# Attention logits made with slots on partitions, weights read from PSUM, flags a stage ahead

### Which function is being tuned?

```python
# first attention (8 heads)
e = jax.nn.leaky_relu(eh[src] + ee + et[dst], negative_slope=NEG_SLOPE)
e_max = jax.ops.segment_max(e, dst, num_segments=N)
ex = jnp.exp(e - e_max[dst])
denom = jax.ops.segment_sum(ex, dst, num_segments=N)
a = ex / denom[dst]
msg = ft[src] * a[:, :, None]
rst = jax.ops.segment_sum(msg, dst, num_segments=N)

# third attention (4 heads, a self loop at every node, no edge term)
e = jax.nn.leaky_relu(a_src[src] + a_dst[dst], NEG_SLOPE)
m = jax.ops.segment_max(e, dst, num_segments=N)
e = jnp.exp(e - m[dst])
denom = jax.ops.segment_sum(e, dst, num_segments=N)
alpha = e / denom[dst]
out = jax.ops.segment_sum(alpha[:, :, None] * h[src], dst, num_segments=N)
```

### What was edited?

Both attentions: a step's logits are made with slots on the partitions (the one-hot matrix is the stationary operand, 8 columns of `et` move); the source heads are added by VectorE (`join`) instead of by a TensorE pass through ScalarE's copy, the leaky step follows on VectorE, and one transpose a chunk (`lay`) brings (step, head) onto the partitions, into the upper part of the PSUM bank, where the scans read it. The copies into `slid` and ScalarE's `bring` and `scale` are gone. The exponential is also written to a PSUM bank `ps_w`, from which the weighing reads it. To make room, `ps_a` has three banks instead of four and `ps_n` shares `ps_c`'s bank. In the first attention the flags are loaded during the stage ahead and reduced between the stages.

```diff
-                    rows[:, b * Q:(b + 1) * Q, 0:D].rearrange("p j (h d) -> p j h d", h=H),
-                    wts[:, c % 2, (m % Q) * Q:(m % Q + 1) * Q, 0:H].unsqueeze(3).broadcast_to([P, Q, H, D // H]),
+                    rows[:, b * Q:(b + 1) * Q, 0:D].rearrange("p j (h d) -> p j h d", h=H),
+                    ps_w[:, c % 2, (m % Q) * Q * H:(m % Q + 1) * Q * H].rearrange("p (j h) -> p j h", h=H).unsqueeze(3).broadcast_to([P, Q, H, D // H]),
...
-                    a.activation(wts[:, c % 2, :, 0:H], ps_c[:, 0:P].rearrange("p (r h) -> p r h", h=H), ACT.Exp).then_inc(raised, 1)
+                    a.activation(ps_w[:, c % 2, 0:P], ps_c[:, 0:P], ACT.Exp).then_inc(raised, 1)
+                    a.activation(wts[:, c % 2, :, 0:H], ps_c[:, 0:P].rearrange("p (r h) -> p r h", h=H), ACT.Exp)
...
-                def leak(c):
-                    dve.wait_ge(closed, c + 1)
-                    dve.wait_ge(scaled, c + 1)
-                    v.tensor_tensor(lt[:, c % 2, :], ps_l[:, c % 2, 0:P], fifth[:], ALU.max).then_inc(leaked, 1)
+                def join(c):
+                    for n in range(c * Q, c * Q + Q):
+                        dve.wait_ge(got[n % R], 64 * (n // R) + 64)
+                    dve.wait_ge(joined, (c + 1) * Q)
+                    dve.wait_ge(laid, c)
+                    at = (c * Q) % R * Q
+                    v.tensor_tensor(flat[:], rows[:, at:at + CS, D:D + H], ps_l[:, c % 2, 0:P].rearrange("p (r h) -> p r h", h=H), ALU.add
+                                    ).then_inc(headed, 1)
+                    dve.wait_ge(headed, c + 1)
+                    v.scalar_tensor_tensor(flat[:], flat[:], 0.2, flat[:], ALU.mult, ALU.max).then_inc(leaked, 1)
...
-                    t.matmul(into, slid[:, n % 2, j, (15 - r) * H:(15 - r) * H + P],
-                             sel_t[:, n % 3, j, :], start=r == 0, stop=False)
-                    if j % 2:
-                        ins = t.matmul(into, wide[:, (15 - r) * H:(15 - r) * H + P], att[:, n % Q, j // 2, :], start=False, stop=False)
+                    if j % 2 == 0:
+                        t.matmul(ps_l[:, (n // Q) % 2, r * H:(r + 2) * H], att[:, n % Q, j // 2, :], we, start=True, stop=False)
+                    ins = t.matmul(into, sel_t[:, n % 3, j, :], et[:, ds(tile, 1), :].rearrange("p a c -> p (a c)"), start=False, stop=j % 2 == 1)
...
-                def close(c):
-                    pe.wait_ge(brought, c + 1)
-                    t.matmul(ps_l[:, c % 2, 0:P], heads[:].rearrange("p r h -> p (r h)"), g.ident[:], start=False, stop=True).then_inc(closed, 1)
+                def lay(c):
+                    pe.wait_ge(leaked, c + 1)
+                    if c >= 2:
+                        pe.wait_ge(lowered, 2 * (c - 1))
+                    t.transpose(lt[:, c % 2, :], flat[:].rearrange("p r h -> p (r h)"), g.ident[:]).then_inc(laid, 1)
...
-                    if k >= 4:
-                        pe.wait_ge(added, k - 3)
-                    t.matmul(ps_a[:, k % 4, 0:C], sel[:, m % 2, j, :], msg[:, m % 2, j, :], start=True, stop=True).then_inc(summed, 1)
+                    if k >= 3:
+                        pe.wait_ge(added, k - 2)
+                    t.matmul(ps_a[:, k % 3, 0:C], sel[:, m % 2, j, :], msg[:, m % 2, j, :], start=True, stop=True).then_inc(summed, 1)
...
                 node_rows(nc, g, [g.x], [(g.ins["L0_gnn_W_fc"], 0, 0)], D + 16, None, [(0, D + 8, ft, g.tab8), (D + 8, D + 16, et, None)], ln=True,
-                          heads=(8, [g.ins["L0_gnn_attn_h"], g.ins["L0_gnn_attn_t"]], 1), pairs=pairs)
+                          heads=(8, [g.ins["L0_gnn_attn_h"], g.ins["L0_gnn_attn_t"]], 1), pairs=pairs,
+                          early=[(cuts[r * 8:(r + 1) * 8, side, :, :].rearrange("p c l -> p (c l)"), g.cut_steps[side, r].partition_broadcast(8), cuts_in)
+                                 for side in range(2) for r in range(W)], after=(g.reordered, 32))
...
+                [("v", lambda v, side=side: v.tensor_reduce(raw[:, side, :], cuts[:, side, :, :], AX_X, ALU.min)) for side in range(2)] +
...
```

More of the change, by code:

```diff
@@ L466, in node_rows @@
 def node_rows(nc, g, srcs, w_drams, cols, bias, sinks, ln=False, xn=None, xt=None, relu_add=None, heads=None, puts=(0, 0), early=(), feed=None,
-              pairs=None, route=None, then=None):
+              pairs=None, route=None, then=None, after=None):
     S = len(srcs)
@@ L551, in _ @@
                     route.load(sp)
+                if after is not None:
+                    sp.wait_ge(*after)
                 for to, of, landed in early:
@@ L807, in edge_attend @@
         ps_l = ps("ps_l", [P, 2, 512])
-        ps_a = ps("ps_a", [P, 4, 512])
+        lt = ps_l[:, :, P:2 * P]
+        ps_a = ps("ps_a", [P, 3, 512])
         ps_c = ps("ps_c", [P, 512])
-        ps_n = ps("ps_n", [P, 512])
+        ps_n = ps_c
+        ps_w = ps("ps_w", [P, 2, 512])
         columns = Columns(nc, ph, g)
@@ L813, in edge_attend @@
         locs_in, att_in = ([sem(f"{n}{b}") for b in range(Q)] for n in ("locs_in", "att_in"))
[L814 to L817, removed]
+        ready, cleared, spread, placed = (sem(x) for x in ("ready", "cleared", "spread", "placed"))
+        away_set, picked, far_set, sel_set, extra_set, raised = (sem(x) for x in (
+            "away_set", "picked", "far_set", "sel_set", "extra_set", "raised"))
+        flags_out = sem("flags_out")
         line_in = [sem(f"line_in{b}") for b in range(2)]
-        blank, slotted, brought = sem("blank"), sem("slotted"), sem("brought")
-        joined, closed, lined, begun, flipped, summed = (sem(x) for x in ("joined", "closed", "lined", "begun", "flipped", "summed"))
+        joined, headed, laid, lined, begun, flipped, summed = (sem(x) for x in ("joined", "headed", "laid", "lined", "begun", "flipped", "summed"))
         leaked, peaked, carried, own, lowered, weighed, added, rescaled = (sem(x) for x in (
@@ L853, in load @@
                                      g.ins["attr_t"][ds(steps[j], 1), :, :].rearrange("a e l -> (a e) l")).then_inc(att_in[b], 16)
[L855 to L861, removed]
                 flags = g.flag_steps.rearrange("(s c r) -> s c r", s=2, r=CS)
-                sp.wait_ge(flagged, 2)
                 with nc.allow_non_contiguous_dma("one number a step"):
@@ L866, in _ @@
                         sp.dma_start(flags[side].rearrange("c r -> r c"), through[0:P:H, side, :]).then_inc(flags_out, 16)
+                for n in range(Q):
+                    load(n)
                 for n in range(Q, NG + 1):
@@ L914, in widen @@
                     a.activation(msg[:, m % 2, :, D:C], wts[:, (m // Q) % 2, (m % Q) * Q:(m % Q + 1) * Q, :], ACT.Copy).then_inc(extra_set, 1)
[L916 to L928, removed]
                 def exponents(c):
@@ L959, in _ @@
                             exponents(i // Q - 1)
[L960 to L963, removed]
                     if 0 <= m + 1 < NG:
@@ L990, in add @@
                     to = acc[:, ds(tile, 1), 0:C].rearrange("p a c -> p (a c)")
[L991 to L999, removed]
-                def leak(c):
-                    dve.wait_ge(closed, c + 1)
-                    dve.wait_ge(scaled, c + 1)
-                    v.tensor_tensor(lt[:, c % 2, :], ps_l[:, c % 2, 0:P], fifth[:], ALU.max).then_inc(leaked, 1)
+                    v.tensor_tensor(to, to, ps_a[:, k % 3, 0:C], ALU.add).then_inc(added, 1)
+                def join(c):
[8 more added lines that the diff above has]
+                    v.scalar_tensor_tensor(flat[:], flat[:], 0.2, flat[:], ALU.mult, ALU.max).then_inc(leaked, 1)
                 def peak(c, side):
-                    dve.wait_ge(leaked, c + 1)
+                    dve.wait_ge(laid, c + 1)
                     if side == 0:
@@ L1017, in carry @@
                     before, now = over[:, (c + 1) % 2, :, :], over[:, c % 2, :, :]
-                    flat = lambda a: a.rearrange("a h r -> a (h r)")
-                    o.then(v.tensor_tensor_scan(flat(back[:])[:, ::-1], line[:, c % 2, 1, ::-1], ps_n[0:1, 2 * P - 1:P - 1:-1], -BIG, ALU.add, ALU.max))
+                    by_row = lambda a: a.rearrange("a h r -> a (h r)")
+                    o.then(v.tensor_tensor_scan(by_row(back[:])[:, ::-1], line[:, c % 2, 1, ::-1], ps_n[0:1, 2 * P - 1:P - 1:-1], -BIG, ALU.add, ALU.max))
                     o.link(v.scalar_tensor_tensor(ends, before[:, :, CS - 1], raw[0:1, 0, c:c + 1], ends, ALU.add, ALU.max))
-                    o.link(v.tensor_tensor_scan(flat(now), line[:, c % 2, 0, :], ps_n[0:1, 0:P], -BIG, ALU.add, ALU.max))
+                    o.link(v.tensor_tensor_scan(by_row(now), line[:, c % 2, 0, :], ps_n[0:1, 0:P], -BIG, ALU.add, ALU.max))
                 def give(c):
@@ L1062, in _ @@
                 o.then(v.memset(over[:], -BIG))
-                o.then(v.memset(given[:], -BIG))
-                o.then(v.tensor_scalar(edge[:, 0:1], g.pidx[:], float(H), -BIG, ALU.is_lt, ALU.mult))
```

(94 more changed lines are left out.)

58 lines of the change are left out of this document (14 added, 44 removed).

### What did one profiled run look like?

One profiled execution on the slowest core, in us unless ns is written; L12 is line 12 of the kernel. 1 busy time (PEld: TensorE's weight loads), 2 busy tenths in 40 slices (PEclk: granted clock), 3 DMA queues, 4 the chain that ended last, 5 costly groups with the idle time before them and its releaser, 6 DMA issues. The chain is left out here.

```text
span 5423.2 us, 79876 instructions
## 1 busy us (share of the span) xinstructions
PE 4224.1 (78%) x21683; PEld 3272.7 (60%) x21684; DVE 3191.2 (59%) x9914; ACT 1901.8 (35%) x4799; POOL 2885.1 (53%) x2834
## 2 busy tenths in 40 slices
PE   2577758999878888999969477774668887788788
PEld 2465646777456665776759355553546776676655
DVE  5688876784468884223432478888355554455563
ACT  1366633333157772100024266652312222122231
POOL 1577747775577761000042477772447776677601
PEclk9699978999989999999879789895889998899988
DMA  3777740000377774675746444442648886788600
GB/s 93 184 228 231 227 115 10 1 1 1 88 231 236 235 230 152 208 241 174 236 158 212 122 128 125 123 117 76 189 137 254 263 262 212 235 266 265 217 16 30
DMA packets 583653, 885.12 MB, mean 163 GB/s; under 512 B 96404, under 2 KB 413262, under 8 KB 583146
## 3 DMA queue, kind: packets, MB, share of 16 engines
q1 hardware_dynamic: 324489, 374.96, 23.7%
q0 software_dynamic: 136576, 360.43, 23.6%
q10 hardware_dynamic: 122208, 145.38, 7.4%
HBM read 679.10 MB, written 201.11 MB: 162 GB/s over the span
## 5 line engine op out<-in xcount | busy, mean ns | idle before, releaser
L3025 POOL DMA_INDIRECT max_rows<-tab,src_r x784 | 741.3, 946 | 284.0 <-issue 228.2
L399 POOL DMA_INDIRECT counts<-put_n,put_at x400 | 498.4, 1246 | 239.5 <-issue 178.7
L3122 DVE TENSOR_TENSOR_SCAN run<-same,run,ps_t 128x256 f32<-128x256 bf16 x392 | 271.4, 734 | 469.8 <-PE ps_t L3067 469.8
L3067 PE MATMUL ps_t<-ident,max_rows 128*128 128x128 f32 x3136 | 420.4, 291 | 157.5 <-DMA max_rows<-tab,src_r 157.4
L1249 POOL DMA_INDIRECT edge_rows<-tab,src_a x416 | 438.7, 1055 | 148.5 <-issue 126.4
L836 POOL DMA_INDIRECT edge_rows<-tab,src_a x416 | 421.6, 1014 | 161.8 <-issue 124.6
L3067 PEld LDWEIGHTS ps_t<-ident,max_rows 128*128 128x128 f32 x3136 | 389.5, 202 | 186.2 <-DMA max_rows<-tab,src_r 185.6
L3102 ACT ACTIVATE back<-ps_b 128x512 f32<-128x512 f32 x392 | 212.8, 595 | 805.1 <-PE ps_b L3079 805.1
L1623 POOL DMA_INDIRECT pair_rows<-tab_kv,src_a x416 | 401.8, 966 | 155.8 <-issue 118.8
L1960 PE MATMUL ps_a<-side,blocks 128*128 128x512 f32 x1950 | 460.4, 392 | 0.8 <-PE ps_a L1960 0.6
L1960 PEld LDWEIGHTS ps_a<-side,blocks 128*128 128x128 f32 x1950 | 366.1, 188 | 83.1 <-issue 3.1
(11 more groups left out here) (556 smaller groups left out, 9808.1 us busy)
## 6 DMA issues: line engine op xcount, KB each, us to landing
blocks<-counts SPq DMA_DIRECT2D x390, 320.0 KB
seg_rows<-back ACTq DMA_DIRECT2D x196, 512.0 KB, 5.3
counts<-zeros ACTq DMA_DIRECT2D x130, 320.0 KB
locs<-loc_slots SPq DMA_DIRECT2D x312, 128.0 KB, 3.1
wf<-in_L_ffn_W SPq DMA_DIRECT2D x57, 512.0 KB, 3.6
att<-in_attr_g SPq DMA_DIRECT2D x196, 128.0 KB
same<-same_rows SPq DMA_DIRECT2D x196, 128.0 KB, 3.9
xs<-counts SPq DMA_DIRECT2D x114, 129.0 KB, 3.4
```

The lines of the kernel that those rows point to most:

```text
L399: nc.gpsimd.indirect_dma_start(out=g.counts, out_offset=bass.IndirectOffsetOnAxis(ap=g.put_at[:, j:j + 1], axis=0), in_=g.put_n[:, j:j + 1 ...
L3025: nc.gpsimd.indirect_dma_start(out=rows[:, b * Q + j, :], out_offset=None, in_=table, in_offset=bass.IndirectOffsetOnAxis(ap=g.src_r[:, n ...
L3067: ins = t.matmul(ps_t[:, n % R, h, at:at + P], rows[:, b * Q + 2 * h + j, c * P:(c + 1) * P], g.ident[:], start=False, stop=c == KD - 1 an ...
L3122: v.tensor_tensor_scan(run[:, b, c, 0:HG], same[:, b, 0:HG], ps_t[:, n % R, 0, c * HG:(c + 1) * HG], run[:, (b - 1) % Q, c, GP - 1:GP], AL ...
```

### How long did it take before?

| | |
|---|---|
| median of 3 runs | 5421.04 us (5417.92 to 5421.34) |
| the profiled execution | 5425.01 us, span 5423.2 us |
| busy, share of the span | TensorE 78%, VectorE 59%, ScalarE 35%, GpSimd 53% |
| gathers of the first attention (L836) | start 124.0 to 706.0 us |
| gathers of the third attention (L1249) | start 3094.1 to 3658.3 us |
| first attention, 271 to 407 us | 103 gathers, 208 matmul instructions `ps_l<-sel_t,slid` (43.0 us), 104 copies `slid<-et` (14.9 us) |

### Did it help?

The edit cost 5.4% of the run time.

The changed kernel takes 5710.76 us, median of 4 runs (5706.11 to 5718.52), beside 5419.48 us (5410.56 to 5421.34) for the one before on the same chip: ratio 1.0543, 95% interval 1.0526 to 1.056. It is about 291 us slower. The profiled execution has a span of 5716.7 us.

A forecast was written before the change was run, and what follows sets the result against it. The prediction took GpSimd's queue of 416 gathers to bound both attentions. Savings of 22, 40 and 25 us, less about 8 us, made 79 us; with some lost at the stages' ends it said 5347 us, range 5300 to 5402 us.

The forecast's parts named there:

- The cheaper logits are off the path, as TensorE has slack.: Both attentions: cheaper logits and dropped copies gain nothing, as TensorE was busy for 103 and VectorE for 113 of 136 us.
- The clock falls and TensorE sets the pace: Both attentions: less TensorE work lowers its clock; 6.0 us a group instead of about 5.35, so 5556 us; slower 0.06.
- Gathers are stretched by a VectorE instruction with two SBUF operands, and an operand in PSUM frees them.: Both attentions: gathers starting during the weighting multiply lengthen, one to 1.66 us from 0.95; weights in PSUM remove most stretching.
- GpSimd's queue sets the pace, so unstretched gathers give 22 us in the first attention and 40 in the third.: Both attentions: 416 gathers each set the pace; at 0.96 us each, 22 us saved in the first, 40 in the third.
- One accumulator bank less is harmless, as VectorE keeps slack.: Both attentions: one accumulator bank less tightens the additions, but VectorE keeps slack; no time was counted for it.
- Early flags give back 25 us of GpSimd's waiting at the start of the first attention, for 8 us in the open.: First attention: 25 of 37 us waiting return, as VectorE no longer stands for flags; moved reductions cost about 8 us.

### Why was the prediction wrong?

The main cause of the measured outcome is TensorE's clock. The change makes the logits by matmuls that move 8 or 16 columns instead of 128, and with those the granted clock stayed at 0.50 (1.2 GHz) through the first attention and at 0.50 to 0.54 through the third, where it had been 0.97 and about 0.9. At that clock a sum takes 1.23 us instead of 0.61, a group of four steps in the first attention 7.16 us instead of about 5.3, and TensorE sets the pace of both stages: it is busy for 131 of 136 us in the first and 124 in the third, and the gathers wait for the weighting. The first attention ends 159.8 us later, and the third adds 130.7 us, 290.5 of the 293.5 us by which the spans differ. With useless 128-column matmuls added, one for each step, the clock was 1.00 and the kernel took 5418.11 us instead of 5710.76. With them in the first 40 of 104 groups only, the clock fell back right after them, and it took 5612.18 us. With the wide logits put back, as many matmuls as the narrow ones, and everything else of the change kept, it took 5419.83 us at a clock of 0.96. With the narrow logits, but weights and banks as before, it took 5662.07 us at 0.51.

Point by point:

- *The cheaper logits are off the path, as TensorE has slack.* This step failed, and it decided the outcome. TensorE had slack only at the full clock, 103 of 136 us busy. With the wide logit passes it had that clock, with the narrow ones it had half. At half the clock the sums alone need 4 x 1.23 = 4.9 us a group, and too little is left for the rest within the old 5.3 us.
- *The clock falls and TensorE sets the pace* was named as the strongest way to the other side, at 6.0 us a group and 5556 us, with a 6% chance for slower. It is what happened, and it was under-sized: 7.16 us a group in the first attention. The 6.0 us is near what the passes of four steps take (2 x 3.05 = 6.1 us); the passes made once a chunk and the waits come on top. The clock of 0.70 in a stretch with TensorE busy for 69.89 of 135 us was read as a risk that widens the range, and the forecast itself was made at the full clock.
- *Gathers are stretched by a VectorE instruction with two SBUF operands, and an operand in PSUM frees them.* This was right. With the weights in PSUM at the old pace (wide logits put back) the mean went from 1014 and 1055 ns to 951 and 950, and the longest gather of the third attention from 1952 to 1123. The changed kernel's own 945 ns owe part to its slower pace: with narrow logits and the weights back in SBUF the means were 952 and 971 ns, though the longest was 1812. Where the step says that only the multiply does it, it says too much: before the change the gather that started at 279.91 us took 1.20 us with no multiply running. It began during an addition with all operands in SBUF (279.85 to 280.28 us). The Trainium skill, in "SBUF — State Buffer", section "SBUF: two separate sides", calls the port pair that VectorE and GpSimd share "an exclusive lock, not a bandwidth split", and counts an instruction with two SBUF inputs among those that take it against a GpSimd one that reads SBUF. These traces agree: a gather of 1.66 us ran until 0.82 us after the multiply ended.
- *GpSimd's queue sets the pace, so unstretched gathers give 22 us in the first attention and 40 in the third.* This failed in the first attention and half failed in the third, apart from the clock. With the wide logits and four accumulator banks the gathers of a steady stretch of the first took 97.5 us instead of 105.5, but as many started (103 in 136 us), and GpSimd waited 13.6 us for the weighting where before it did not wait: the loop of weighting, sum and addition ran at the same pace right behind the queue. In a steady stretch of the third 109 gathers started where 100 did, and from first to last gather the stage took 33 us less, but from first to last sum only 16 us less.
- *One accumulator bank less is harmless, as VectorE keeps slack.* Wrong. With three banks and the wide logits TensorE's matmuls waited 77.5 us in the first attention for VectorE's additions; with four they no longer did. The kernel takes 1.0003 times the time before with three and 0.9941 with four. VectorE was busy for 108.53 of 136 us there, so slack over a whole stretch does not mean that an addition comes when its bank is due.
- *Early flags give back 25 us of GpSimd's waiting at the start of the first attention, for 8 us in the open.* The 8 us were nearly right: the gathers begin 10 us later (134.1 instead of 124.0 us). The first sum came at 187.9 instead of 214.3 us, with the wide logits and four banks. But GpSimd's waits for the weighting did not shrink: 45.8 us in all instead of 37.1, as they now fall in the steady part. Of all this 17.4 us reached the end of the stage.

### What carries over to other kernels?

Before you make matmuls narrower, look at the granted clock of the stage and work out its TensorE time at the lower level too: less work there can cost half of the engine's speed, and then all that rode in its slack is on the path. A queue that never waits can still have a loop right behind it that could go no faster: find how fast that loop could go before you count the queue's saving. In the first attention here 8 us of shorter gathers in a stretch became 13.6 us of waiting. When a change needs room in PSUM, take it from halves of a bank before taking a buffer from a ring that two engines turn; here the fourth accumulator was worth 0.6%.

### What did the runs show of the hardware?

- A TensorE that the trace shows as busy for 131.06 of 136 us can stay at the lower clock: in the changed kernel it was 0.50 in every stretch of the first attention from 272 to 816 us. The Trainium skill, in "TensorE: Matmul & The Clock Gate", part "The HAM clock gate", puts it that "the default state is throttled, and activity releases the throttle". The traces agree in that the clock follows what TensorE did: with passes of 8, 16 and 265 columns it stayed at 0.50, with one of 128 columns added for each step it rose to 1.00, and it fell to 0.50 again once these ended.
- Useless work can pay: 832 added matmuls took 293 us off the changed kernel.
- In the added matmuls' kernel with four accumulator banks the clock of the first attention was lower again, 0.89 in the stretch from 272 to 408 us where three banks had 1.00, though TensorE was busier (125.77 against 120.78 us). Why was not tested.
- The multiply costs the same with an operand in PSUM: 1216 ns instead of 1226 for 128 x 1024 numbers.
